# Layer-norm centring folded into the weights, shorter products for the sums, new fillers and a new step order in a conv-mixer and MoE block

### Which function is being tuned?

```python
x = x + conv_ref(_ln_c(x))          # _ln_c: over the 64 channels, eps 1e-6
t = tokens(x);  t = t + ffn_ref(_ln_t(t))        # _ln_t: over the 64 channels, eps 1e-5

# conv_ref
zxbcdt = u @ W_in.T                  # 64 -> z 128 | xBC 160 | dt 8
dt  = softplus(zxbcdt[dt] + dt_bias)
xBC = silu(depthwise_conv3x3(xBC) + conv_b)      # xs 128 | B 16 | C 16
KV  = sum_l B * (xs * dt * exp(A_log))           # per image and head
y   = (C @ KV + xs * D) * silu(z)
out = W_out @ (layernorm(y) * ln_g + ln_b)
# ffn_ref: 8 experts, top 2 by softmax of xf @ gate_w + gate_b
y_e = gelu(xf @ W1[e] + b1[e]) @ W2[e] + b2[e];  out = sum_e weight_e * y_e
```

### What does the change do?

1. **Centring moves into the weights.** At the start DVE sums the rows of `wx_raw`, `wz_raw`, `wbd_raw` and subtracts the mean (`tap`, `wz`, `wb`); w1 and the router's weights are multiplied by the centring matrix on PE and copied out by ACT (`wc0` to `wc2`, `we0` to `we2`). `xn` and `xn2` now scale x itself, and the steps `cen`, `c2`, `c2c` go.
2. **Short sum products.** `st` and `st2` are two products with 32 output rows each over 512 columns: one of x with a matrix that holds the mean columns and the softplus (or router) columns, one of the squares with the mean columns. ACT copies 34 rows of the result (`cc`, `cc2`), PE turns them in four transposes of 34 rows (`tt`, `tt2`), and DVE makes the variance from mean and mean square in 4 instructions (`ve`, `ve2`). The steps `var`, `v2`, `dt`, `gt` go. Routing multiplies the logits by the norm's scale (one instruction more) and starts from `pw2`, not from `xn2`.
3. **Moved between engines.** `rx`, `rxg`, `rx2` (128x512) and `bcp` (128x256) go from DVE to ACT. The weight loads and two small ones go from SP's queue to ACT's. The POOL memsets start with `junk`, and `ini` is no step of the list any more. The softplus series stays on DVE, in steps `sf` (3 instructions), `sp` (8) and `sg` (3), 17 in all with `dtv` as before.
4. **Table dummies.** `tE`, `tS`, `tG` are ACT instructions on 2 columns that ask for the Exp, Silu or Gelu table ahead of the first real use.
5. **Gates in halves.** `gw` reads `gates` in four DMAs, experts 0 to 3 first, then 4 to 7, each half with a semaphore of its own; `m0` waits for the first, `m4` for the second.
6. **Order and fillers.** `PLAN` is new; 18 fillers in place of 12: nine ahead of `wt0`, three ahead of `st0`, six ahead of `st1`. The store step is now `so`.
7. Softplus tiles, `ve`, `r1` have four buffers in place of two.

```diff
+busy0 busy0 busy0 busy0 busy0 busy0 busy0 busy0 busy0 wt0 wb0 tap0 wn0 busy0 busy0 busy0 st0 sq0 tT0 wz0
+cc0 tt0 tU0 tV0 ve0 ea0 tf0 te0 pw0 sq1 tg0 busy0 busy0 busy0 busy0 busy0 busy0 st1 rb0 dtv0
+rx0 cc1 ex0 tt1 bd0 xn0 sf0 cv00 bcp0 k00 ve1 cv10 k10 pw1 nm0 rx1 cv20 wc00 k20 sp0
+tS0 bcs0 xs00 z0 rb1 we00 sg0 xs10 sz00 xt00 sz10 xn1 xt10 bt0 dtv1 cv01 v00 tE0 ex1 btc0
...
+u00 xn20 rt10 cv22 cwt0 tG0 h00 gs01 rt20 sf2 u10 cwc0 xs02 gw0 y11 k22 xs12 z2 ps1 gs11
+sz02 sp2 bcs2 xt02 xt12 stc1 sz12 stt1 bt2 d00 pj1 gst1 h10 sg2 pwg1 v02 btc2 u20 v12 a00
...
+m61 a51 rt03 rx23 h02 d71 a61 xn23 th3 u12 u03 h12 m71 a71 rt13 d02 h03 a02 so1 u22
+h22 m02 u13 gw3 rt23 d12 cwt3 h13 a12 m12 u32 d03 cwc3 d22 h32 a22 u42 u23 m22 h42
+d32 a32 h23 u52 m32 h52 d42 u33 m42 a42 h62 u62 m03 d52 a52 d13 m52 d62 m13 h33
...
-                    for q in range(2):
-                        sp.dma_start(gates[p][C * q:C * q + C, :, :],
-                                     cwd[p][E * q:E * q + E, :].unsqueeze(0).broadcast_to([C, E, HT])
-                                     ).then_inc(d_gate.sem, 16)
+                    for k in range(2):
+                        part = slice(E // 2 * k, E // 2 * k + E // 2)
+                        for q in range(2):
+                            sp.dma_start(gates[p][C * q:C * q + C, part, :],
+                                         cwd[p][E * q + part.start:E * q + part.stop, :].unsqueeze(0)
+                                         .broadcast_to([C, E // 2, HT])).then_inc(d_gate[k].sem, 16)
...
+                if step in ("tE", "tS", "tG"):
+                    act.wait_ge(i_pool, POOL_SPARE)
+                    act.activation(spare[:, 1:2], spare[:, 0:1], {"tE": ACT.Exp, "tS": ACT.Silu, "tG": ACT.Gelu}[step])
...
+                elif step == "rx":
+                    if g > 1:
+                        act.wait_ge(spread.sem, spread.at(g - 2, 1))
+                    act.wait_ge(rstd.sem, rstd.at(g, 1))
+                    act.activation(r1w[p][:].rearrange("p (t c) -> p t c", c=C), bcast(r1[g], C), ACT.Copy).then_inc(wide.sem, 1)
...
+            def moments(msq, out, means, squares, eps, c, g):
+                dve.tensor_copy(out[:], means).then_inc(c.sem, 1)
+                dve.wait_ge(c.sem, c.at(g, 1))
+                dve.tensor_tensor(msq[:], out[:], out[:], ALU.mult).then_inc(c.sem, 1)
+                dve.wait_ge(c.sem, c.at(g, 2))
+                dve.scalar_tensor_tensor(out=out[:], in0=squares, scalar=eps, in1=msq[:],
+                                         op0=ALU.add, op1=ALU.subtract).then_inc(c.sem, 1)
+                dve.wait_ge(c.sem, c.at(g, 3))
+                dve.tensor_scalar(out[:], out[:], eps, None, ALU.max).then_inc(c.sem, 1)
...
-                    pe.matmul(b0[:], centring[:], xin[g][:], start=True, stop=True).then_inc(cen.sem, 1)
...
+                    pe.matmul(b0[0:SC, :], stat_x[:], xin[g][:], start=True, stop=True)
+                    pe.matmul(b0[SC:2 * SC, :], onesb[:], sq[p][:], start=True, stop=True).then_inc(stat1.sem, 1)
+                elif step == "tt":
+                    pe.wait_ge(stat1_in.sem, stat1_in.at(g, 1))
...
                     for j in range(TJ):
-                        ins = pe.matmul(b1[:, 2 * j:2 * j + 2], sq[p][:, P * j:P * j + P], onesb[:], start=True, stop=True)
-                    ins.then_inc(var.sem, 1)
+                        ins = pe.transpose(b1[:, SR * j:SR * j + SR], s1[p][:, P * j:P * j + P], ident[0:SR, 0:SR])
+                    ins.then_inc(turned1.sem, 1)
```

More of the change, by code:

```diff
@@ L18 @@
 PLAN = """
[L19 to L28, removed]
@@ L84, in two, with four @@
             return [sb(f"{name}{k}", shape, dt) for k in range(2)]
+        def four(name, shape, dt=f32):
+            return [sb(f"{name}{k}", shape, dt) for k in range(NG)]
         def sem(name):
@@ L135, in metaformer_block @@
         xin = [sb(f"xin{k}", [P, HT]) for k in range(NG)]
-        xc = two("xc", [P, HT])
         sq = two("sq", [P, HT])
-        ve = two("ve", [P, NT])
-        r1 = two("r1", [P, NT])
+        s1 = two("s1", [SR, HT])
+        msq1 = four("msq1", [P, TJ, 2])
+        ve = four("ve", [P, TJ, 2])
+        r1 = four("r1", [P, NT])
         r1w = two("r1w", [P, HT])
@@ L146, in metaformer_block @@
         sz = two("sz", [P, 2, HT])
[L147 to L154, removed]
+        dtv = four("dtv", [P, NT, NH])
+        dta = four("dta", [P, NT, NH])
+        dtu = four("dtu", [P, NT, NH])
+        dtd = four("dtd", [P, NT, NH])
+        dts = four("dts", [P, NT, NH])
+        dtq = four("dtq", [P, NT, NH])
+        dtp = four("dtp", [P, NT, NH])
+        dA = four("dA", [P, NT, NH])
         bT = two("bT", [P, 2, GI, BC])
@@ L336, in _ @@
[L336 to L351, removed]
+            def made(ins):
+                ins.then_inc(i_pool, 1)
+            made(pool.memset(junk[:], 1.0))
@@ new lines, in _ @@
+            made(pool.memset(ident[:], 0.0))
+            pool.wait_ge(i_pool, 2)
+            made(pool.affine_select(out=ident[:], in_=ident[:], compare_op=ALU.not_equal, fill=1.0, base=0,
+                                    pattern=[[-1, P]], channel_multiplier=1))
+            for t in (stat_x, stat_t2, onesb):
+                made(pool.memset(t[:], 0.0))
+            pool.wait_ge(i_pool, 6)
+            for t in (stat_x, stat_t2, onesb):
+                for r in range(2):
+                    made(pool.memset(t[C * r:C * r + C, r:r + 1], 1.0 / C))
@@ new lines, in _ @@
+            pool.wait_ge(i_pool, 12)
+            made(pool.memset(wbc[:], 0.0))
+            made(pool.memset(spare[:], 1.0))
+            made(pool.memset(halves[:], -0.5))
+            made(pool.memset(gw[:], 0.0))
+            made(pool.memset(pad[0][:], 0.0))
+            made(pool.memset(bcp[0][:], 0.0))
+            made(pool.memset(pad[1][:], 0.0))
+            made(pool.memset(bcp[1][:], 0.0))
+            made(pool.memset(centring[:], 0.0))
+            pool.wait_ge(i_pool, 21)
+            for r in range(2):
+                made(pool.memset(centring[C * r:C * r + C, C * r:C * r + C], -1.0 / C))
@@ new lines, in _ @@
+            pool.wait_ge(i_pool, 23)
+            made(pool.tensor_tensor(centring[:], centring[:], ident[:], ALU.add))
+            for k in range(2):
+                made(pool.memset(bT[k][:], 0.0))
+            made(pool.memset(onesd[:], 1.0 / DI))
+            made(pool.memset(own[:], 0.0))
+            pool.wait_ge(i_pool, 28)
+            for i in range(GI):
+                made(pool.memset(own[BC * i:BC * i + BC, i % 2:i % 2 + 1], 1.0))
+            pool.wait_ge(i_pool, 32)
+            for e in range(E):
+                made(pool.memset(rank[:, e:e + 1], float(E - e)))
@@ L398, in _, with bcast @@
         def _(act):
+            act.dma_start(wbd_raw[:], twice(W_in[2 * DI:2 * DI + BC + NH, :])).then_inc(d_wbd, 16)
+            act.dma_start(wx_raw[:], twice(W_in[DI:2 * DI, :])).then_inc(d_wx, 16)
+            act.dma_start(wz_raw[:], twice(W_in[0:DI, :])).then_inc(d_wz, 16)
+            act.dma_start(dtb[:], rows(dt_bias, P)).then_inc(d_dt, 16)
+            act.dma_start(alog[:], rows(A_log, P)).then_inc(d_dt, 16)
+            def bcast(t, n):
+                return t[:].unsqueeze(2).broadcast_to([P, t.shape[1], n])
             def steps(step, g):
```

596 lines of the change are left out of this document (314 added, 282 removed).

### What does the profiler show before the change?

The page is one execution under the profiler, slowest core; times in us unless marked ns, Lnnn a source line. Parts: engine busy times, 40 slices in busy tenths (PEclk is TensorE's granted clock), DMA queues, the critical chain, the costliest instruction groups (busy, mean ns, idle before and its releaser), DMA issues.

```text
span 206.1 us, 2710 instructions
## 1 busy us (share of the span) xinstructions
PE 180.7 (88%) x885; PEld 81.1 (39%) x885; DVE 117.1 (57%) x307; ACT 91.0 (44%) x156; POOL 66.2 (32%) x82
## 2 busy tenths in 40 slices
PE   3969997999999989849999989989796999489970
PEld 1555345844365534426633426423233332122210
DVE  0255275467788895627399865993736923134350
ACT  2222015422653297642283276566263667234720
POOL 7060003000603000208204305424744244252883
PEclk9975797579999999985699999999999999958998
DMA  3217500000000004950002970003970029800004
GB/s 81 54 15 135 124 0 0 0 2 0 0 3 0 3 2 108 203 102 5 0 0 57 203 153 5 0 23 86 203 153 3 0 57 229 180 3 0 0 0 102
DMA packets 7559, 11.82 MB, mean 57 GB/s; under 512 B 3762, under 2 KB 6970, under 8 KB 7034
## 3 DMA queue, kind: packets, MB, share of 16 engines
q1 hardware_dynamic: 7546, 11.66, 26.2%
HBM read 10.48 MB, written 1.18 MB: 57 GB/s over the span
## 4 chain that ended last, share of the span: by engine, by line
PE 58%; DMA 13%; POOL 9%; issue 7%; DVE 7%; ACT 2%; POOLq 1%; SPq 0%; DVEq 0%; ACTq 0%
PE pm L895 13%; DMA gates<-cwd 11%; POOL acc L392 6%; PE pe L1011 5%; PE pe L1024 5%; PE pe L895 4%; PE pr L1028 3%; PE pm L881 2%; PE pm L858 2%; PE pr L969 2%; DMA cwd<-cwS 2%; PE pr L986 1%; PE pm L934 1%; PE pr L955 1%; PE pr L979 1%
## 5 line engine op out<-in xcount | busy, mean ns | idle before, releaser
L392 POOL TENSOR_TENSOR acc<-acc,tmp 128x512 f32<-128x512 f32 x28 | 35.4, 1272 | 43.4 <-DVE tmp L809 43.0
L517 ACT ACTIVATE hid<-pe,b1T 128x512 f32<-128x512 f32 x48 | 30.3, 682 | 22.5 <-PE pe L1011 22.4
L809 DVE SCALAR_TENSOR_TENSOR tmp<-pe,b2T,gates 128x512 f32<-128x512 f32 x24 | 18.0, 749 | 19.5 <-PE pe L1024 13.0
L1011 PE MATMUL pe<-fst,w 64*128 64x512 f32 x96 | 28.5, 671 | 0.5 <-ACT hid L517 0.4
L895 PE MATMUL pm<-pad,wT 64*128 64x512 f32 x108 | 27.2, 641 | 0.0
L1024 PE MATMUL pe<-hid,w 128*64 128x512 f32 x96 | 26.6, 632 | 0.2 <-DVE tmp L809 0.2
L376 POOL TENSOR_TENSOR rg<-ge,halves 128x8 f32<-128x8 f32 x4 | 6.8, 1708 | 43.0 <-DVE ge L766 43.0
L895 PEld LDWEIGHTS pm<-pad,wT 64*128 64x128 f32 x108 | 10.8, 201 | 14.5 <-issue 14.5
L541 DVE SCALAR_TENSOR_TENSOR bcc<-bcp,cw_bc,bcc 128x256 f32<-128x256 f32 x32 | 15.5, 484 | 1.0
L517 ACT ACTIVATE hid<-pm,b1T 128x512 f32<-128x512 f32 x16 | 10.1, 683 | 10.7 <-PE pm L1011 5.6
L809 DVE SCALAR_TENSOR_TENSOR tmp<-pm,b2T,gates 128x512 f32<-128x512 f32 x8 | 6.0, 751 | 14.7 <-PE pm L1024 10.1
(11 more groups left out here) (200 smaller groups left out, 280.3 us busy)
## 6 DMA issues: line engine op xcount, KB each, us to landing
gates<-cwd SPq DMA_DIRECT2D x8, 1024.0 KB, 9.5
xin<-in_x_dram SPq DMA_DIRECT2D x8, 128.0 KB, 3.5
out_dram<-acc SPq DMA_DIRECT2D x8, 128.0 KB, 2.4
w<-in_L_ffn_W_dram SPq DMA_DIRECT2D x3, 256.0 KB, 4.4
cwd<-cwS SPq DMA_DIRECT2D x4, 32.0 KB, 1.6
wx_raw<-in_L_conv_W_in_dram SPq DMA_DIRECT2D x1, 64.0 KB, 2.2
wz_raw<-in_L_conv_W_in_dram SPq DMA_DIRECT2D x1, 64.0 KB, 1.9
cw_bc<-in_L_conv_conv_w_dram SPq DMA_DIRECT2D x4, 1.1 KB, 1.8
```

What stands on the lines that cost most here:

```text
L392: pool.tensor_tensor(acc[p][:], (x2 if e == 0 else acc)[p][:], tmp[ln][e % 2][:], ALU.add).then_inc(summed[ln].sem, 1)
L517: act.activation(hid[ln][e % 2][:, q, :], expert_banks(g)[q][:], ACT.Gelu, bias=b1T[:, e:e + 1]).then_inc(hid_in[ln].sem, 1)
L809: dve.scalar_tensor_tensor(out=tmp[ln][e % 2][:], in0=expert_banks(g)[2][:], scalar=b2T[:, e:e + 1], in1=gates[p][:, e, :], op0=ALU.add, o ...
L1011: ins = pe.matmul(expert_banks(g)[q][:], w1[half, e, :], fst[p][half, :], start=True, stop=True)
```

### How long did it take before?

| | us |
|---|---|
| three runs | 200.51, 207.96, 200.47 |
| median | 200.51 |
| span of the profiled execution, first to last instruction | 206.1 |
| PE busy, mean granted clock | 180.7, 0.904 |
| DVE, ACT, POOL busy | 117.1, 91.0, 66.2 |

### What did the forecast say?

PE was taken to set the pace, apart from a few places. 207.96 - 8.9 - 3.6 - 2.1 - 1.2 - 6.7 - 7.1 + 3 = 181.4, and 183.1 against the short runs, gave 182 us, range 174 to 193.

### What happened to the run time?

Run time went down by 11.3%.

The change takes the kernel to 178.11 us (median of 4 runs, 177.62 to 178.48), beside 202.55 us for the kernel before (4 runs, 200.47 to 207.96). The ratio is 0.8867, with a 95% interval of 0.8812 to 0.8921: 11% faster. The forecast was 182.0 in 174 to 193. The profiled execution took 178.48, so 2.0 us lie around its span.

A forecast was written before the change was run, and what follows sets the result against it.

The forecast's parts named there:

- Gates in halves (-6.7 and -7.1): PE's standstills at the gated products of groups 0 and 3 go (-3.4, -3.3), and the dips after both (-4.2, -2.9).
- landed within 8 us: Sign named in advance: the gates' first half lands within 8 us; half a transfer was taken as 5.7, bounds 5.7 and 8.
- PE's own work (-8.9): Both norms: short sum products and transposes replace centring, variance and softplus or logits products, less 2.3 for folding weights; net -8.9 us.
- Rival A: Saved PE work turns into waits, as expert steps hang on one another; -8.9 counts half, 189.5 us; chance 0.18.
- the terms for the clock: Dips won back: first conv -2.1, and behind the two gate standstills -4.2 and -2.9 at most.
- ACT behind POOL (+3): ACT's widenings wait for POOL's power three times a group with a Gelu queued behind; +3 us, bounds 0 to 8.
- The start (-3.6): Before the first conv: the new order starts it at 15.4 instead of 19.00 us, -3.6.
- The clock in the first conv (-2.1): Six fillers and st1 fill PE's gap before the conv; if they keep the clock, -2.1 us, bounds 0 and -2.1.
- the Silu table (-1.2): The 1.28 us table load before the first xs is asked for earlier by tS: -1.2 us.
- B: Rival: clock dips stay or new ones come because PE has less to do; two more give 192 us; chance 0.12.
- C: Rival: the short products do not run side by side, eight times 1.1 us more, 191 us; chance 0.05.
- D: Rival: slower than before, ACT becomes the gate as widenings waiting for POOL hold the Gelus; 208 us; chance 0.04.

The follow-up runs named there:

- three-edit kernel: The kernel before with gates in halves, six fillers ahead of the first rb and one early Silu instruction on ACT before xs00: 183.19 us, ratio 0.9096.

### Why was the prediction right, point by point?

**Gates in halves (-6.7 and -7.1): right, and the largest part.** Taking the halves back costs 12.7 us, where 13.8 was forecast. Of the 11.9 on the page, standstills are 7.8, over the 6.7 forecast, and the clock behind them 4.1, under the 7.1. A half lands in a median of 8.2 us, the upper bound, not in 5.7, which fits two halves that share the engines. The first half of group 0, issued at 62.97, lets the gated product start at 71.59, 8.6 us later, so "landed within 8 us" was missed. DVE still waits 1.7 us for it and 0.9 in group 3. The first of these reaches PE by way of `kv`, which stands behind `m00` on DVE:

```profile
72.72 1.14 PE L1021 MATMUL pm<-bc,kv 64*128 64x256 f32 x8 [0.93 <-DVE kv L826]
```

**PE's own work (-8.9): the sizes were right, what they count was not.** In the timeline of the three-edit kernel, from start to next start, `v2` takes 50.24 to 51.23 and `gt` 56.23 to 57.23; in the kernel after, the transposes of `tt2` take 48.74 to 49.11, under the 0.4 forecast. PE busy fell by 6.7 between the two (165.1 to 158.4). The time fell by 5.1, of which 1.0 lies ahead of the first conv (15.64 to 14.67), so -4.1 answers to -8.9 and +3 together, which make -5.9. No run separates these two. Idle time of PE grew from 16.6 to 18.1. Work added again (the sums twice) counted 0.7 to 0.8; at 0.7 the 8.9 would be 6.2, an estimate. The step that failed is to count PE's saved work one for one: a part of it turns into idle time. Rival A was true in part. PE busy, forecast near 165, is 158.4: the three edits alone took 15.6 off it (180.7 to 165.1), against 9.2 in the terms for the clock.

**ACT behind POOL (+3): the waits came, their price is not shown.** In the new order the move to ACT is worth 7.3 us, but this is no measure of the term: on DVE in this order the widening stands behind six routing instructions, and in the kernel before it did not. I priced only the Gelus that a waiting widening holds up on ACT, and did not ask where the new order would put it on DVE. The waits exist (13 us in the kernel after). The longest with a Gelu behind it is 3.85 us, in front of `rgw` at 95.75. It did hold the Gelu up: its product had ended at 90.18, and it began at 96.28. But PE had conv products to do and was busy for all of 90 to 98 us. The other long one (4.11 us, at 19.36) comes before any Gelu. Against the kernel before, even the sign of the term stays open. ACT's busy time was forecast at 101.6 and is 101.4. DVE's was forecast at 114.6 and is 119.8, partly since its small instructions are stretched by POOL (below).

**The start (-3.6): came, for another reason.** The conv starts at 14.67, a little before the 15.4 forecast. But the halves alone reach 14.84 and the fillers 15.18 with the old start. The 3.6 was the cost of a dip in one execution; the new start gives 0.2 beside the halves and 1.0 beside the three edits. That the conv starts near the forecast is luck in part. The step that failed is the use of one execution's 19.00 as if the order made it.

**The clock in the first conv (-2.1) and the Silu table (-1.2): too small together.** From the halves alone to the three edits it is 6.9 us against 3.3. Between first conv and first `u`, the kernel with halves takes 50.2 us, the one with fillers 47.0 and the one with all three 44.3, each in one execution: the dips of the first 50 us covered more than the first 12 products. The term for the table priced the load and not the dip behind PE's standstill, which the windows of the kernel with halves show. The term for the first conv had a cause that the runs do not bear out. The kernel with halves has no filler there, its PE stands still for the same 1.55 us in front of `rb0` as in the kernel before, and its first 12 products take 2.78 us at a clock of 1.00. So this dip differs between executions, and that fillers prevent it is not shown. In the kernel after, the six fillers and the dummies can go at no cost. For the load the new place of `bcs0` explains it; what holds the clock without the fillers was not tried. The load still has no drain behind it: it ends at 62.65 and `xs` starts at 62.66. On this the Trainium skill, "ScalarE: Activation LUTs", section "What ACT_TABLE_LOAD costs", gives 1.283 us for the load, as here, and 1.38 for a drain, which no row here shows.

**The sum.** Forecast -26.6 from the profiled 207.96, measured -29.5. By blocks: the three edits on the old kernel gave 207.96 to 183.53, 24.4, for which the terms (with the start) are 20.7; the rest gave 5.1 (1.0 of it at the start), where the terms are 8.9 less 3. So the first block came 3.7 short, since dips cost more than was priced, and the second was 0.8 too large. The two misses offset each other only a little. In the second block a +3 that no run measured stands against the 8.9, which counted PE's work in full; that the block comes out near is luck in part.

**Rivals.** B fell: the granted clock is 0.994. C fell: the pair takes 0.97. D fell for this kernel (ACT has 8% of the chain), and the series on POOL shows how it would have looked.

### What carries over to other kernels?

Look for the one long transfer that a queue waits for, and cut it so that the first user gets its part early: the standstill and the half-clock stretch behind it go together, here 12.7 us. Before a start time or a stretch is priced, ask whether its clock digits dip, since another execution may not have the dip. When a small step moves to another engine, price what stands in front of it in either queue as well as what will stand behind it in the new one.

### What did the runs show of the hardware that was not expected?

A small DVE instruction with two SBUF inputs can take as long as the POOL addition that runs beside it. The timeline of the kernel after, around 77 and 135 us:

```profile
76.73 1.26 POOL L422 TENSOR_TENSOR acc<-acc,tmp 128x512 f32<-128x512 f32 x1 [3.03 <-DVE tmp L885]
76.76 1.26 DVE L617 TENSOR_TENSOR msq<-ve 128x8 f32<-128x8 f32 x1
...
134.39 2.68 POOL L422 TENSOR_TENSOR acc<-acc,tmp 128x512 f32<-128x512 f32 x2
...
134.72 1.03 DVE L647 TENSOR_TENSOR lg<-lg,gb 128x64 f32<-128x64 f32 x1
135.78 0.22 DVE L650 TENSOR_REDUCE m<-lg 128x8 f32<-128x64 f32 x1
136.03 1.13 DVE L652 TENSOR_TENSOR ld<-lg,m 128x64 f32<-128x64 f32 x1
```

And the timeline of the kernel before, at its fourth `rgw` (the other three take 0.43 each):

```profile
146.40 1.26 POOL L392 TENSOR_TENSOR acc<-acc,tmp 128x512 f32<-128x512 f32 x1
146.53 1.41 DVE L771 COPY rgw<-rg 128x512 f32<-128x512 f32 x1 [0.90 <-POOL rg L376]
```

The square of 128x8 values starts 0.03 us after the addition and ends with it; without POOL's addition beside it the same instruction takes 0.18. The two-input instructions at 134.72 and 136.03 (the reduction between them is not held) end with the first and the second addition. The widening takes 1.41 instead of 0.42. This agrees with the Trainium skill, "SBUF — State Buffer", section "Who interferes with whom": a DVE instruction with two SBUF inputs contends with a GpSimd instruction that reads SBUF, and a copy in a 2-port mode and a GpSimd instruction block each other for the whole of an instruction. That the widening ran in such a mode is not shown. The measured times also mean that a group's mean (304 ns for L617 in the kernel after) hides two kinds of case, and that one of the three small instructions per norm, all priced at 0.17, can cost 1.26 on the path.

An instruction of 128x64 on POOL in the series takes 0.32 to 0.50 us, by the groups of that kernel.
